# A graph network's node columns: 98 of 128 nodes instead of 100, and other step sizes in four node loops

## The edit

`NI` falls from 100 to 98, so the tables have 12,544 rows instead of 12,800 and one-column operations number 98. The search goes by seven columns instead of five (14 steps, not 20), the first normalisation by fourteen instead of ten (7 steps, not 10), the node update by seven instead of ten (14 steps, not 10), the final part by seven instead of five (14 steps, not 20). The search's buffer `entries` moves from an allocation of its own into a part of `node_sums` that is free in that stage.

```diff
-    NI = 100
+    NI = 98
...
-    NB = 10
+    NB = 14
     NSTEP = NI // NB
-    NS = 5
+    NB3 = 7
+    NSTEP3 = NI // NB3
+    NS = 7
     SSTEP = NI // NS
     SLOTS = 4
...
-        def norm_step(chain, k, stats, small, var_made, dev_made, made, result):
...
+        def norm_step(chain, k, n, stats, small, var_made, dev_made, made, result):
...
-            for i in range(NB):
-                chain.inc(nc.vector.bn_stats(stats[:, i, :], nodes[:, bass.ds(k * NB + i, 1), :].rearrange("p a c -> p (a c)")))
+            for i in range(n):
+                chain.inc(nc.vector.bn_stats(stats[:, i, :], nodes[:, bass.ds(k * n + i, 1), :].rearrange("p a c -> p (a c)")))
...
-            entries = tensor(s1, "entries", [P, SLOTS, NS, GRP], I16)
+            entries = node_sums[:, 0:SLOTS * NS * GRP // 2].bitcast(I16).rearrange("p (u i f) -> p u i f", u=SLOTS, i=NS)
...
-            max_in = tensor(s3, "max_in", [P, 2, NB, C])
-            node_idx = tensor(s3, "node_idx", [P, 2, NB], I32)
+            max_in = tensor(s3, "max_in", [P, 2, NB3, C])
+            node_idx = tensor(s3, "node_idx", [P, 2, NB3], I32)
...
-                    at_least(pool, max_got[s], 16 * NB * r)
-                    nc.gpsimd.tensor_copy(node_idx[:, s, :], end_row[:, bass.ds(k * NB, NB)]).then_inc(idx_copied, 1)
+                    at_least(pool, max_got[s], 16 * NB3 * r)
+                    nc.gpsimd.tensor_copy(node_idx[:, s, :], end_row[:, bass.ds(k * NB3, NB3)]).then_inc(idx_copied, 1)
                     at_least(pool, idx_copied, k + 1)
                     at_least_apart(pool, max_used, k - 1, pool_passed)
-                    for i in range(NB):
+                    for i in range(NB3):
...
-                    norm_step(norm_chain, k, stats, small, var_made, dev_made, normed_made, lambda i: normed[:, s, i, :])
-
-                pipeline(dve, NSTEP, 2, [(0, step)])
+                    norm_step(norm_chain, k, NB3, stats, small, var_made, dev_made, normed_made, lambda i: normed[:, s, i, :])
+
+                pipeline(dve, NSTEP3, 2, [(0, step)])
...
-            NC = 5
+            NC = 7
...
-                    sp.wait_ge(out_done[s], 16 * (STEPS // Q + (s == full % Q)))
+                    sp.wait_ge(out_done[s], 16 * (-(-(STEPS - s) // Q) + (s == full % Q)))
```

More of the change, by code:

```diff
@@ L136, in gnn_kernel @@
     OUT_OF_RANGE = 1.0e6
-    assert 3 * P < NBLK <= 4 * P and N < PAD_DST and NGRP <= 1024
+    assert 3 * P < NBLK <= 4 * P and N < PAD_DST and NGRP <= 1024 and SSTEP == 2 * NSTEP and NB // 2 <= 8
     def dram(name, shape, dt=F32):
@@ L196, in gnn_kernel @@
         floor_at = spare_at + IPP
-        assert NI * P >= 2 * NI * C and NI * HID >= floor_at + CO + NI and KH * W == NBLK and KH * P == IPP
-        def norm_step(chain, k, stats, small, var_made, dev_made, made, result):
+        assert SLOTS * NS * GRP // 2 <= src_at and NI * P >= 2 * NI * C and NI * HID >= floor_at + CO + NI and KH * W == NBLK and KH * P == IPP
+        def norm_step(chain, k, n, stats, small, var_made, dev_made, made, result):
             dve = chain.eng
             chain.start(k)
-            for i in range(NB):
-                chain.inc(nc.vector.bn_stats(stats[:, i, :], nodes[:, bass.ds(k * NB + i, 1), :].rearrange("p a c -> p (a c)")))
+            for i in range(n):
+                chain.inc(nc.vector.bn_stats(stats[:, i, :], nodes[:, bass.ds(k * n + i, 1), :].rearrange("p a c -> p (a c)")))
             chain.wait()
@@ L217, in norm_step @@
             chain.end()
-            for i in range(NB):
-                nc.vector.tensor_scalar(result(i), nodes[:, bass.ds(k * NB + i, 1), :].rearrange("p a c -> p (a c)"),
+            for i in range(n):
+                nc.vector.tensor_scalar(result(i), nodes[:, bass.ds(k * n + i, 1), :].rearrange("p a c -> p (a c)"),
                                         mean[:, i:i + 1], inv[:, i:i + 1], ALU.subtract, ALU.mult).then_inc(made, 1)
-        NORM_LINKS = NB + 7
+        NORM_LINKS = 7
         def affine_of_norm(chain, root_ready, root_made, stats, sums, gain, shift, g, be):
@@ L534, in _ @@
                 entry_chain = Chain(dve, sem("entry_chain"), NS)
-                norm_chain = Chain(dve, sem("norm_chain"), NORM_LINKS)
+                norm_chain = Chain(dve, sem("norm_chain"), NB + NORM_LINKS)
                 def find_group(r, s):
@@ L567, in norm @@
                     at_least_apart(dve, normed_turned, k - 1, dve_passed)
-                    norm_step(norm_chain, k, stats, small, var_made, dev_made, normed_made, lambda i: normed[:, s, i, :])
+                    norm_step(norm_chain, k, NB, stats, small, var_made, dev_made, normed_made, lambda i: normed[:, s, i, :])
                 def add_bias(r, s):
@@ L799, in gnn_kernel @@
         with ExitStack() as s3:
-            max_in = tensor(s3, "max_in", [P, 2, NB, C])
-            node_idx = tensor(s3, "node_idx", [P, 2, NB], I32)
+            max_in = tensor(s3, "max_in", [P, 2, NB3, C])
+            node_idx = tensor(s3, "node_idx", [P, 2, NB3], I32)
             mid_max = tensor(s3, "mid_max", [P, 3, C])
-            at_mid = tensor(s3, "at_mid", [P, 2, NB, C])
+            at_mid = tensor(s3, "at_mid", [P, 2, NB3, C])
             b2_all = tensor(s3, "b2_all", [P, C])
[L805 to L809, removed]
+            with_mid = tensor(s3, "with_mid", [P, NB3, C])
+            stats = tensor(s3, "stats3", [P, NB3, 6])
+            small = tensor(s3, "small3", [P, 8, NB3])
+            normed = tensor(s3, "normed3", [P, 2, NB3, C])
+            table_rows = tensor(s3, "table_rows", [P, 2, NB3, C])
             max_got = [sem(f"max_got{i}") for i in range(2)]
@@ L827, in store @@
                     at_least(sp, relu_made, k + 1)
-                    sp.dma_start(table_v[:, bass.ds(k * NB, NB), :], table_rows[:, s, :, :]).then_inc(table_out[s], 16)
-                pipeline(sp, NSTEP, 2, [(0, store)])
+                    sp.dma_start(table_v[:, bass.ds(k * NB3, NB3), :], table_rows[:, s, :, :]).then_inc(table_out[s], 16)
+                pipeline(sp, NSTEP3, 2, [(0, store)])
                 for s in range(2):
-                    sp.wait_ge(table_out[s], 16 * (NSTEP // 2))
+                    sp.wait_ge(table_out[s], 16 * (NSTEP3 // 2))
             @block.gpsimd
@@ L837, in gather @@
                     k = r * 2 + s
-                    at_least(pool, max_got[s], 16 * NB * r)
-                    nc.gpsimd.tensor_copy(node_idx[:, s, :], end_row[:, bass.ds(k * NB, NB)]).then_inc(idx_copied, 1)
+                    at_least(pool, max_got[s], 16 * NB3 * r)
+                    nc.gpsimd.tensor_copy(node_idx[:, s, :], end_row[:, bass.ds(k * NB3, NB3)]).then_inc(idx_copied, 1)
                     at_least(pool, idx_copied, k + 1)
                     at_least_apart(pool, max_used, k - 1, pool_passed)
-                    for i in range(NB):
+                    for i in range(NB3):
                         pool.indirect_dma_start(out=max_in[:, s, i, :], out_offset=None, in_=max_edges,
                                                 in_offset=bass.IndirectOffsetOnAxis(ap=node_idx[:, s, i:i + 1], axis=0)).then_inc(max_got[s], 16)
-                pipeline(pool, NSTEP, 2, [(0, gather)])
+                pipeline(pool, NSTEP3, 2, [(0, gather)])
             @block.scalar
@@ L853, in step @@
                     nc.scalar.activation(small[:, 3, :], small[:, 2, :], ACT.Sqrt).then_inc(dev_made, 1)
-                    at_least(act, normed_made, NB * (k + 1))
+                    at_least(act, normed_made, NB3 * (k + 1))
                     at_least(act, table_out[s], 16 * r)
                     nc.scalar.activation(table_rows[:, s, :, :], normed[:, s, :, :], ACT.Relu).then_inc(relu_made, 1)
-                    nc.scalar.activation(norm_deg[:, bass.ds(k * NB, NB), 0:C], normed[:, s, :, :], ACT.Relu).then_inc(kept, 1)
-                pipeline(act, NSTEP, 2, [(0, step)])
+                    nc.scalar.activation(norm_deg[:, bass.ds(k * NB3, NB3), 0:C], normed[:, s, :, :], ACT.Relu).then_inc(kept, 1)
+                pipeline(act, NSTEP3, 2, [(0, step)])
             @block.vector
@@ L864, in _ @@
                 join_chain = Chain(dve, sem("join_chain"), 8)
-                norm_chain = Chain(dve, sem("norm_chain3"), NORM_LINKS)
+                norm_chain = Chain(dve, sem("norm_chain3"), NB3 + NORM_LINKS)
                 def step(r, s):
                     k = r * 2 + s
-                    cols = bass.ds(k * NB, NB)
+                    cols = bass.ds(k * NB3, NB3)
                     join_chain.start(k)
@@ L872, in step @@
                         part = with_mid[:, :, :] if b == 0 else at_mid[:, b - 1, :, :]
-                        join_chain.inc(nc.vector.tensor_tensor(part, mid_max[:, b, :].unsqueeze(1).broadcast_to([P, NB, C]),
-                                                               spans_mid[:, b, cols].unsqueeze(2).broadcast_to([P, NB, C]), ALU.add))
```

(8 more changed lines are left out.)

## The program it belongs to

```python
h = jnp.maximum(_layernorm(x, axis=-1), 0.0)
# layer 0: max over the edges of a node
edge_features = jnp.concatenate([h[dst], h[src] - h[dst]], axis=-1)
m = jax.nn.relu(edge_features @ W1 + b1) @ W2 + b2
out = jax.ops.segment_max(m, dst, num_segments=12500)
x = x + jnp.where(jnp.isfinite(out), out, 0)
# layer 1: sum over the edges of a node
h = jnp.maximum(_layernorm(x, axis=-1), 0.0)
e = jnp.concatenate([h[src], edge_attr], axis=1)
e = jax.nn.relu(_bn(e @ W1a + b1a, g1a, be1a)) @ W2a + b2a
s = jax.ops.segment_sum(e, dst, num_segments=12500)
n = jnp.concatenate([h, s], axis=1)
x = x + jax.nn.relu(_bn(n @ W1b + b1b, g1b, be1b)) @ W2b + b2b
```

## Where the time went without the edit

| | us |
|---|---|
| time before, median of 3 (5359.89 to 5370.35) | 5362.03 |
| span of the profiled execution | 5881.6 |
| busy GpSimd (POOL) | 3763.8 |
| busy VectorE (DVE) | 2407.0 |
| busy TensorE matmul (PE) | 2132.4 |
| busy ScalarE (ACT) | 1147.2 |

### Profiler output for the unedited kernel

One profiled execution on the slowest core, in us unless ns is written; L12 is line 12 of the kernel. 1 busy time (PEld: TensorE's weight loads), 2 busy tenths in 40 slices (PEclk: granted clock), 3 DMA queues, 4 the chain that ended last, 5 costly groups with the idle time before them and its releaser, 6 DMA issues. The chain is left out here.

```text
span 5881.6 us, 27215 instructions
## 1 busy us (share of the span) xinstructions
PE 2132.4 (36%) x6371; PEld 1168.9 (20%) x6371; DVE 2407.0 (41%) x3005; ACT 1147.2 (20%) x1966; POOL 3763.8 (64%) x3772
## 2 busy tenths in 40 slices
PE   2012222222222222220144344444444344457776
PEld 1001101111010111100022222222222222235555
DVE  5324444444444444446322222222222222259995
ACT  6100000000000000000111111111111111148884
POOL 5667777777777777776666666666666666621112
PEclk9986666566666656665566665666666666668887
DMA  9523323233333333331233333333333333359993
GB/s 352 174 61 82 79 72 80 72 80 75 77 79 73 79 72 80 73 75 38 49 99 88 98 99 88 88 98 88 98 88 99 98 88 98 91 215 423 424 421 124
DMA packets 352728, 710.63 MB, mean 121 GB/s; under 512 B 147428, under 2 KB 219082, under 8 KB 305875
## 3 DMA queue, kind: packets, MB, share of 16 engines
q1 hardware_dynamic: 206708, 573.33, 27.7%
q0 software_dynamic: 119328, 128.91, 11.0%
q10 hardware_dynamic: 26534, 6.66, 0.5%
HBM read 363.85 MB, written 344.74 MB: 120 GB/s over the span
## 5 line engine op out<-in xcount | busy, mean ns | idle before, releaser
L721 POOL DMA_INDIRECT hid<-send_table,node_sums x1664 | 1748.7, 1051 | 554.5 <-issue 554.5
L981 POOL DMA_INDIRECT pairs<-norm_table,node_sums x1664 | 1570.5, 944 | 793.6 <-issue 476.0
L735 PE MATMUL ps_msg<-hidden,w_quarters 128*128 128x512 f32 x832 | 612.3, 904 | 1858.5 <-ACT hidden L748 1171.7
L1001 PE MATMUL ps_hid<-pairs_t,w1a 128*128 128x512 f32 x832 | 684.4, 917 | 1211.5 <-ACT pairs_t L1033 620.3
L1085 DVE TENSOR_SCALAR hid<-ps_hid,vec 128x512 f32<-128x512 f32 x416 | 311.3, 748 | 1743.5 <-DMA mid_row<-recv_table,mid_idx 972.6
L735 PEld LDWEIGHTS ps_msg<-hidden,w_quarters 128*128 128x128 f32 x832 | 237.2, 300 | 2233.0 <-ACT hidden L748 1231.7
L775 DVE STREAM_TRANSPOSE send_t<-hid 128x1024 f32<-128x1024 f32 x104 | 131.0, 1259 | 1274.6 <-DMA hid<-send_table,node_sums 1274.6
L1033 ACT COPY pairs_t<-ps_pairs 128x512 f32<-128x512 f32 x416 | 244.1, 587 | 1721.2 <-remote 1369.2
L748 ACT ACTIVATE hidden<-joined 128x1024 f32<-128x1024 f32 x104 | 109.9, 1056 | 2358.2 <-DMA entries<-dst_groups,group_idx 1236.4
L1218 DVE TENSOR_TENSOR_SCAN total<-ps_mask,total,hid 128x1024 f32<-128x1024 f32 x208 | 488.7, 2350 | 48.7 <-PE ps_mask L1168 26.1
L1001 PEld LDWEIGHTS ps_hid<-pairs_t,w1a 128*128 128x128 f32 x832 | 180.6, 270 | 1296.5 <-ACT pairs_t L1033 661.1
(11 more groups left out here) (163 smaller groups left out, 1949.7 us busy)
## 6 DMA issues: line engine op xcount, KB each, us to landing
hid_edges<-hid SPq DMA_DIRECT2D x104, 1024.0 KB
hid<-hid_edges SPq DMA_DIRECT2D x104, 1024.0 KB
hid_edges<-rows SPq DMA_DIRECT2D x104, 1024.0 KB
recv_edges<-node_sums SPq DMA_DIRECT2D x52, 1024.0 KB
hid<-recv_edges SPq DMA_DIRECT2D x416, 128.0 KB
max_edges<-hid SPq DMA_DIRECT2D x416, 128.0 KB
edge_in<-in_edge_attr_dram SPq DMA_DIRECT2D x415, 128.0 KB
hid<-send_table,node_sums POOLq DMA_INDIRECT x1664
```

The source lines that it names most:

```text
L721: pool.indirect_dma_start(out=send_in[:, s, j * C:(j + 1) * C], out_offset=None, in_=send_table, in_offset=bass.IndirectOffsetOnAxis(ap=sr ...
L735: mm = nc.tensor.matmul(ps_msg[k % M][:, d, :], w2_quarters[:, b, d, :], hidden[:, s % 2, b, :], start=b == 0, stop=b == BANDS - 1)
L981: pool.indirect_dma_start(out=pairs[:, s, j, 0:C], out_offset=None, in_=norm_table, in_offset=bass.IndirectOffsetOnAxis(ap=src_cols[:, k / ...
L1001: nc.tensor.matmul(ps_hid[s % 2][:, :], w1a[:, :], pairs_t[:, s % 2, :], start=True, stop=True).then_inc(multiplied, 1)
```

## Expected

The prediction took GpSimd's scatters and gathers to bound the setup's scatter and the node update, the edge stages unchanged; -2.7 + 0 - 2.5 - 4 = -9 us gave 5353 us, between 5340 and 5365.

## Timing with the edit

The kernel needs nearly the same time, 0.37% less.

| | before | after |
|---|---|---|
| time, median | 5360.62 us (5359.58 to 5370.35) | 5341.75 us (5341.49 to 5343.58) |
| ratio, with its 95% interval | | 0.9963 (0.9951 to 0.9976) |

The kernel is 18.9 us faster. The time lies in the stated range of 5340 to 5365 us, near its low end; the gain is twice the 9 us of the prediction's sum.

The account below looks back on a forecast made before the run.

Parts of the forecast that it names:

- the 9 us of the prediction's sum: Whole kernel: -2.7 setup, 0 node update, -2.5 running sum's end, -4 final part, giving 5353 us.
- forecast at no change: Node update: fourteen steps of 8.7 + 3.0 us make 164 us against 161; the last step's shorter tail returns about 3.
- 3.7 us of a step's 16.1 us: Node update before: ten gathers take 12.4 us of the period, 3.7 belong to the step, about 2 to one long gather.
- estimated 3.0 us of a step of seven: Node update: with additions of 0.7 times the width, the step's own 3.7 us become 3.0 us.
- forecast at -2.7 us: Setup's scatter of receiver rows: GpSimd-bound at 1.37 us per column, two columns fewer save 2.7 us.
- only adds slack: Setup's group search: fourteen steps instead of twenty count 0, as VectorE waits for the floor fill.
- forecast at -2.5 us: Last gathers of the running sums: behind the last chunk three gathers become one, 2.5 us saved.
- forecast at -4 us: Final part: matmuls of 42.9 us and scalings of 25.1 us lose 2%, six hand-overs go; 4 us together.
- 0.5 us for each of six hand-overs fewer: Final part: six steps fewer drop six hand-overs, at an estimated 0.5 us each.
- The way to lose that the prediction named: Node update: 3.7 us per step do not shrink, 174 us, 12.5 more; kernel about 5373 us; slower had chance 0.07.

Follow-up runs that it names:

- the two experiments with 100 columns here: The kernel before with only the node update in sevens over 98 columns, 5347.83 us; the kernel before with wide operations' operands in PSUM, 5331.66 us.

## Afterwards

### Why the prediction was right in its direction and counted half of the gain

The kernel went from 5360.6 to 5341.75 us, ratio 0.9963 (0.9951 to 0.9976). The main cause is the node update: its span fell from 175.4 to 159.6 us, because GpSimd's gathers stand for less time beside VectorE's wide operations (98 gathers of 110.5 us together, instead of 100 of 126.9 us). With that stage alone changed the kernel took 5347.83 us, 14.2 us less than before.

**The node update was forecast at no change (3 us more in steps, 3 us less at the end); it gained 15.8 us.** This is the step that failed. The reading was right that GpSimd's gathers set the stage's pace, that 3.7 us of a step's 16.1 us are not gathers' own time, and that most of it is a gather held beside VectorE's wide additions. What was mis-sized is what a narrower step keeps of it: estimated 3.0 us of a step of seven, measured 10.5 - 7 x 1.24 = 1.8 us as the mean over the steps. That is 14 x 1.2 = 16.8 us over the stage. This part falls by more than the width, because the holds do not only get shorter, most of them go. At ten columns VectorE's operations of 0.82 us held four gathers of a step: one to 2.90 us, and three more, beside the following maxima and additions, to about 1.4 us each. At seven columns these operations take 0.62 us, and in most steps a gather beside them starts just as one of them ends and takes 0.94 to 1.02 us; over the stage the gathers are 98 x (1.127 - 0.944) = 17.9 us longer than undisturbed, 1.28 us a step, which is nearly the one long gather alone; with 0.49 us for a step's copy of the indices that makes the 1.8 us. At ten columns it was 100 x (1.269 - 0.944) = 32.5 us, 3.25 us a step. That the gathers fall so well between the operations at seven columns was not foreseen and is partly luck; no other width was measured. Of the 15.8 us the width of seven brought 8.3: with steps of ten over 98 columns the stage took 167.9 us, 7.5 us less than over 100, by two gathers, a narrower last step and 2.5 us less waiting at its end.

The cause of the hold is shown: with VectorE's wide operations reading one operand from PSUM instead of both from SBUF, at ten columns per step, the hundred gathers took 94.7 us instead of 126.9, the stage 144.2 us, the kernel 5331.66 us. The narrower steps gain by taking a part of that wait.

**The setup was forecast at -2.7 us; it gained about 5.** The forecast was that the search for each node's first edge, in fourteen steps instead of twenty, only adds slack, as VectorE waits for the last of the transfers that fill the receivers' array with a floor. That held in the experiments: in those with twenty steps and with fourteen VectorE waits 26 to 28 us for it. Timeline of VectorE, its first instruction behind that wait, in the kernel with the old setup (only its node update changed) and in the kernel after:

```profile
184.48 0.47 DVE L589 MEMSET node_sums<- 32x492 int32 x1 [26.31 <-DMA recv_edges<-node_sums]
```

```profile
182.49 0.47 DVE L588 MEMSET node_sums<- 32x492 int32 x1 [27.83 <-DMA recv_edges<-node_sums]
```

The profile of before, from which the slack was forecast, does not show it: there VectorE searched until 185 us and came to the same instruction without a wait for the floor. Timeline of VectorE before:

```profile
185.13 0.17 DVE L558 SCALAR_TENSOR_TENSOR start_f<-group_f,count 128x5 f32<-128x5 f32 x1
...
186.19 0.47 DVE L586 MEMSET node_sums<- 32x492 int32 x1 [0.16 <-issue]
```

From the first scatter to the next stage it takes 137.5 us instead of 140.0 with 100 columns, so the two scatters fewer saved 2.5 us; the forecast of 2.7 took a row with 0.39 us between scatters, where the usual row has 0.30. What was missed is that the floor itself is written some 2 us earlier; why was not tested.

**The end of the running sum was forecast at -2.5 us, for two gathers fewer behind its last store; the stage gained nothing.** In the trace of the kernel after, from the last store to the next stage it takes 17.8 us instead of the 21.3 and 22.0 of the two experiments with 100 columns here, so the fewer last gathers are paid out. But the stream before them is 549 us instead of 542 and 545, and the stage stays at 566.4 us against 563.9 and 566.4. In its middle the DMA engines are busy throughout, at 416 GB/s instead of 421. The place of the tables in HBM is not the main reason: with the tables padded to their old size the stream took 547 us and the kernel 5343.28. The reason is open.

**The final part was forecast at -4 us; it lost 1.5.** Most of the forecast was 0.5 us for each of six hand-overs fewer between steps. No run shows such a price, and the saving is not there. Timeline of the kernel after, TensorE's products of two steps:

```profile
5268.81 1.67 PE L1307 MATMUL ps_hid<-sum_t,w_sum 128*128 128x512 f32 x4
...
5271.08 1.67 PE L1307 MATMUL ps_hid<-sum_t,w_sum 128*128 128x512 f32 x4
```

The period is 2.27 us for seven columns, 0.324 us each. Before, the same products of two steps:

```profile
5805.11 1.25 PE L1305 MATMUL ps_hid<-sum_t,w_sum 128*128 128x512 f32 x4
5806.73 1.25 PE L1305 MATMUL ps_hid<-sum_t,w_sum 128*128 128x512 f32 x4
```

That is 1.62 us for five, 0.324 us each. The loop runs at one price per column at both widths, so the hand-over of a step costs nothing that shows; two columns fewer are 0.65 us of it, and wider steps fill and drain the two loops more slowly: the first result is stored 8.8 us after the batch norm instead of 6.6, and the program ends 3.0 us after its last store's start instead of 2.1.

The way to lose that the prediction named, that the 3.7 us of a node-update step do not shrink with its width, was the opposite of what happened: they shrank by half, to 1.8 us.

That the time still lies in the stated range is luck: the node update and the setup gained about 18 us more than forecast, and the running sum and the final part 8 to 10.5 us less. Had these two come as forecast, the time would have been 5331 to 5334 us, below the range.

### What to carry to other kernels

Where GpSimd issues gathers one after another, look at the longest of them in the timeline against VectorE's operations: one that ends a fixed time (here 0.82 us) after a run of VectorE's with both operands in SBUF is held by it. Reading one of the operands from PSUM took the whole wait away here (a hundred gathers in 94.7 us instead of 126.9), where a narrower step took a part. Price what a step costs by the column at both widths: if the cost per column is already the same from step to step, as in the final part, larger steps brought nothing and lengthened the fill and the drain.

### What the runs showed of the hardware beyond that

Not only gathers are held: GpSimd's copy of a few indices took 0.20 us on average with steps of ten and 0.49 us with steps of seven, where it came to lie beside VectorE's maxima. Timeline of the kernel after:

```profile
2475.78 1.29 DVE L879 TENSOR_TENSOR with_mid<-with_mid,at_mid 128x448 f32<-128x448 f32 x2
2476.58 0.54 POOL L841 COPY node_idx<-end_row 128x7 int32<-128x7 int32 x1
```

The copy ends at 2477.12 us, 0.05 us after the maxima. The fourteen copies, four more than before, took back 4.8 us of the gain, about 4 of them by the hold.
